# Six softmax buffers instead of four and eight, another hand-written order of all steps, and a setup that turns x ahead of three weights

## The chip, the cores and the metric

The kernel runs on one NeuronCore of a Trainium2 chip. The time is that of one execution on the device, in microseconds (us). The kernel before was timed in three runs.

## The reference, cut to what matters

For each of 128 images (128 rows of 512 features, and a 128x128 adjacency matrix) two layers follow each other, each with a residual and a layer norm:

```python
# layer 0: graph attention, softmax over axis 1
alpha = einsum('bno,bmo->bnm', x @ wq0, x @ wk0)
alpha = softmax(maximum(alpha, 0) * (adj != 0), axis=1)
x = layernorm(x + einsum('bnm,bmo->bno', alpha, x @ weight))
# layer 1: masked attention, 16 heads of 32
q, k, v = heads(x @ Wq + bq), heads(x @ Wk + bk), heads(x @ Wv + bv)
s = where(adj == 0, -inf, q @ k.T / sqrt(32))
x = layernorm(x + merge(softmax(s) @ v) @ Wo + bo)
```

## The kernel before, in words

Every product runs as three float16 matmuls over a high and a low part of each operand (`split_product`), so ScalarE writes the high part of each result ("hi") and VectorE the low part ("lo"). Layer 0 uses one matrix A = wq0 wk0^T, which the setup computes.

The images go through in 32 groups of four. A group is cut into named steps: `t` (A times x, four jobs of 12 matmuls), `alpha` (two jobs), `z` (four small jobs, x times the attention p0), `g` (times weight, one job for each image, then residual and statistics), `norm0` and `y_parts` (layer norm and hi/lo), `yT` (DMA transpose), `q`, `k` (four jobs each), `v` (one for each image), `S` (the scores of an image's 16 heads, in four banks), then for each of 16 softmax units (four of an image, four heads each) `sm` (mask and maximum, VectorE), `exp` (ScalarE), `rc` (reciprocal, VectorE), `nm` (normalize, GpSimd), `P` (hi on ScalarE, lo on VectorE), `pT` (DMA transpose) and `PV`; then for each image `o` (evacuate `pv_bank`), `fin` (times Wo, residual, statistics) and `norm1` (layer norm; on SyncE the store).

The order of the steps of each engine is written out by hand in five lists, `PE_ORDER`, `ACT_ORDER`, `DVE_ORDER`, `POOL_ORDER` and `SP_ORDER`. An entry is (step, number, age): in period p the list handles group p minus age. `schedule` unrolls a list into 32 periods and their rims. Each engine takes its list strictly in order, and each step waits on semaphores for what it reads and for the buffers that it writes. Any wait thus holds all later steps of that engine, DMA issues of SyncE included.

Seven PSUM banks form a ring (`RING`). The jobs take the next bank in the order of `PE_ORDER`, and `S` takes four at once. A job waits until the job seven turns before it has been evacuated: for a front job until its lo part is out, for a bank of `S` until that bank's `sm` is done. The eighth bank, `pv_bank`, takes all `PV` and is freed by `o`.

The part of `PE_ORDER` around the longest gap is, before and after alike:

```python
("v", 3), ("PV", 0..3), ("S", 3), ("fin", 0), ("v", 0), ("q", 0), ("k", 0), ("k", 1), ("k", 2)
```

Here `v` 3 to `fin` 0 are of one group and `v` 0 to `k` 2 of the next. Before, four `PV` and then `q` 1 follow; after, `q` 1 follows at once.

The setup of the kernel before loads wq0 and wk0, turns them on TensorE, and multiplies them (L378) while ScalarE and VectorE split five other weights (L492, L576). Then come A's parts, a product of bv and Wo (L384) and its sum into `bo_all`. All engines wait for `setup_done` to reach 10, and only then is x split and turned and `t` of group 0 begun.

Of the kernel before, what the change touches and what calls it, by code (L numbers as in the profile page):

```python
# [32 lines left out]
SM_BUFS = 8  # L33
# [72 lines left out]
def count(g, per_group, k):  # L106
    return g * per_group + k


def graph_layers(nc, x, adj, w0, wq0, wk0, wq, bq, wk, bk, wv, bv, wo, bo, out):  # L110
    groups = x.shape[0] // GB
    pe_steps, act_steps, dve_steps, pool_steps, sp_steps = (
        schedule(order, groups) for order in (PE_ORDER, ACT_ORDER, DVE_ORDER, POOL_ORDER, SP_ORDER))
# [18 lines left out]
    with ExitStack() as ctx:
# [73 lines left out]
        setup_done = sem("setup_done")
        x_loaded = [sem(f"x_loaded{b}") for b in range(GB)]
# [564 lines left out]
```

## Time and profile before

| | |
|---|---|
| median of three runs | 2528.19 us (2526.74 to 2529.77) |
| the profiled execution's own time | 2528.38 us |
| its span, first to last instruction | 2526.6 us |
| busy share | PE 96%, DVE 83%, ACT 78%, POOL 50% |
| mean granted TensorE clock | 0.993 |

PE is TensorE, PEld its weight loads, DVE VectorE, ACT ScalarE, POOL GpSimd and SP SyncE, the queue that issues all DMAs. The profiled execution takes 1.8 us more than its span. A difference of 0.2%, about 5 us, can be told from none.

### The profile page before, as it was taken

To read this page: it belongs to the slowest core of one execution; us is meant where nothing else is said; L and a number is where in the kernel's file an instruction comes from. 1 tells how busy PE (TensorE), PEld (TensorE's weight loads), DVE (VectorE), ACT (ScalarE), POOL (GpSimd) and SP (SyncE) were. 2 spreads that over 40 slices of the span, in tenths; PEclk is the share of its full clock that TensorE was granted. 3 is DMA by queue.
4 is the path that set the end of the run, shared out by engine and by line. 5 is a ranking of instruction groups with operands and counts; after the bars stand their busy time and mean duration, and the time that the engine had idled before them with its cause. 6 is when DMAs were issued, how large, how long until landed. Compare 5 with 4: busy or idle time off the path is not lost.

```text
span 2526.6 us, 69988 instructions
## 1 busy us (share of the span) xinstructions
PE 2426.7 (96%) x24648; PEld 1248.1 (49%) x24648; DVE 2094.5 (83%) x7508; ACT 1959.1 (78%) x6286; POOL 1268.5 (50%) x1800
## 2 busy tenths in 40 slices
PE   6899999999999999999999999999999999999996
PEld 3445555445555445555455555455555455554452
DVE  4588888888888888888888888888888888888887
ACT  3478778788778788778788778887787887787877
POOL 0254544554544554544555545555545555545555
PEclk9999999999999999999999999999999999999998
DMA  5256655666656655655666656665556765665646
GB/s 164 61 100 120 120 105 114 131 117 121 118 106 113 130 116 117 122 105 112 134 116 117 117 105 114 133 121 108 120 108 116 132 122 104 116 115 116 128 90 118
DMA packets 888046, 293.22 MB, mean 116 GB/s; under 512 B 834832, under 2 KB 851216, under 8 KB 887696
## 3 DMA queue, kind: packets, MB, share of 16 engines
q1 hardware_dynamic: 887696, 288.75, 58.7%
q8 instruction: 196, 3.21, 0.5%
q14 instruction: 154, 1.26, 0.2%
HBM read 49.55 MB, written 33.55 MB: 33 GB/s over the span
## 4 chain that ended last, share of the span: by engine, by line
PE 63%; DVE 9%; ACT 8%; POOL 8%; issue 5%; DMA 5%; SPq 1%; ACTq 0%; POOLq 0%; DVEq 0%
PE ring L362 58%; ACT e L551 4%; PE pv_bank L472 3%; DVE sm L679 3%; DMA pT<-p_p 3%; POOL y_p L731 2%; PE ring L460 2%; DVE ln L661 2%; POOL ln L725 2%; DVE y_sb L658 2%; DMA yT<-y_p 1%; POOL yb L745 1%; ACT p_p L559 1%; POOL ln L727 1%; ACT y_sb L529 1%
## 5 line engine op out<-in xcount | busy, mean ns | idle before, releaser
L735 POOL TENSOR_TENSOR e<-e,einv 128x512 f32<-128x512 f32 x512 | 585.9, 1155 | 968.9 <-DVE einv L690 968.5
L551 ACT ACTIVATE e<-sm,nmax 128x128 f32<-128x128 f32 x2048 | 790.0, 389 | 7.7 <-DVE nmax L679 7.7
L576 DVE SCALAR_TENSOR_TENSOR p_p<-e,p_p 128x512 f16<-128x512 f32 x512 | 447.6, 880 | 52.1 <-ACT p_p L559 48.6
L679 DVE CUSTOM_DVE_ANT_0 sm<-ring,maskb 128x128 f32<-128x128 f32 x2048 | 460.5, 281 | 32.9 <-PE ring L460 32.0
L559 ACT ACTIVATE p_p<-e 128x512 f16<-128x512 f32 x512 | 314.3, 621 | 186.5 <-DMA pT<-p_p 136.3
L362 PE MATMUL ring<-W_O,oT 128*128 128x512 f16 x1536 | 356.9, 382 | 36.1 <-DVE oT L576 35.5
L551 ACT ACTIVATION_READ_ACCUMULATOR e<-sm,nmax 128x1 f32 x2048 | 386.5, 189 | 0.0
L362 PE MATMUL ring<-xT,W_A 128*128 128x512 f16 x1536 | 349.8, 381 | 10.6 <-DMA xT<-x_p 10.5
L362 PE MATMUL ring<-yT,W_Q 128*128 128x512 f16 x1536 | 347.4, 379 | 9.9 <-DMA yT<-y_p 8.2
L362 PE MATMUL ring<-W_V,yT 128*128 128x512 f16 x1536 | 348.9, 380 | 4.7 <-DMA yT<-y_p 4.6
L362 PE MATMUL ring<-W,bT 128*128 128x512 f16 x1536 | 342.0, 379 | 2.0 <-DVE bT L576 2.0
L362 PE MATMUL ring<-yT,W_K 128*128 128x512 f16 x1536 | 341.9, 379 | 0.0
L362 PEld LDWEIGHTS ring<-W_O,oT 128*128 128x128 f16 x1536 | 148.3, 98 | 217.9 <-DVE oT L576 41.8
L362 PEld LDWEIGHTS ring<-yT,W_Q 128*128 128x128 f16 x1536 | 145.6, 98 | 194.0 <-issue 23.8
L362 PEld LDWEIGHTS ring<-yT,W_K 128*128 128x128 f16 x1536 | 148.9, 98 | 184.8 <-issue 8.5
L362 PEld LDWEIGHTS ring<-W_V,yT 128*128 128x128 f16 x1536 | 149.1, 98 | 180.6 <-DMA yT<-y_p 5.7
L362 PEld LDWEIGHTS ring<-xT,W_A 128*128 128x128 f16 x1536 | 145.1, 98 | 187.5 <-issue 13.5
L362 PEld LDWEIGHTS ring<-W,bT 128*128 128x128 f16 x1536 | 147.6, 98 | 179.3 <-DVE bT L576 2.5
L529 ACT ACTIVATE y_sb<-y_sb,ln 128x512 f32<-128x512 f32 x128 | 104.1, 813 | 155.1 <-POOL ln L727 155.0
L667 DVE SCALAR_TENSOR_TENSOR qk<-ring,bqk,qk 128x512 f16<-128x512 f32 x256 | 181.6, 743 | 37.2 <-ACT qk L506 36.8
L504 ACT ACTIVATE bT<-ring 128x512 f16<-128x512 f32 x256 | 151.3, 591 | 72.1 <-PE ring L362 63.1
L745 POOL TENSOR_TENSOR yb<-y_sb,bo_all 128x512 f32<-128x512 f32 x128 | 178.2, 1392 | 52.2 <-DVE z_sb L699 52.1
(83 smaller groups left out, 3336.5 us busy)
## 6 DMA issues: line engine op xcount, KB each, us to landing
x_sb<-in_x SPq DMA_DIRECT2D x128, 256.0 KB, 2.6
out_x<-z_sb SPq DMA_DIRECT2D x128, 256.0 KB, 2.9
adj_i<-in_adj SPq DMA_DIRECT2D x32, 256.0 KB, 2.9
pT<-p_p SPq DMA_TRANSPOSE x512, 3.3
xT<-x_p SPq DMA_TRANSPOSE x128, 2.9
yT<-y_p SPq DMA_TRANSPOSE x128, 2.9
y_sb<-in_L_gnn_wq SPq DMA_DIRECT2D x1, 1024.0 KB, 5.5
yb<-in_L_gnn_wk SPq DMA_DIRECT2D x1, 1024.0 KB, 7.7
```

The costliest lines, as they stand in the source:

```text
L362: mm = pe.matmul(bank, left(a), right(b), start=(k == 0 and n == 0), stop=(k == of - 1 and n == 2))
L460: mm = pe.matmul(s_bank(g, k, r)[:, t * P:(t + 1) * P], qk[rows, 0, a, t, tok], qk[rows, 1, b, t, tok], start=(n == 0), stop=(n == 2))
L472: mm = pe.matmul(pv_bank[h * DH:(h + 1) * DH, quad * P:(quad + 1) * P], v_p[:, a, n, cols], pT[:, k % PT_BUFS, b, h, :], start=(m == 0), s ...
L504: i = act.activation(dst, src, ACT.Copy, scale=scale)
L529: act.activation(y_sb[:, k, :], y_sb[:, k, :], ACT.Identity, bias=ln0[:, k, 10:11], scale=ln0[:, k, 9:10]).then_inc(y_ready, 1)
L551: act.activation(e1[:, count(g, STEPS, k) % E_BUFS, h, :], sm[:, count(g, STEPS, k) % SM_BUFS, h, :], ACT.Exp, scale=-1.0, bias=nmax[:, co ...
L559: act.activation(p_p[:, count(g, STEPS, k) % P_BUFS, HI, :], e1[:, count(g, STEPS, k) % E_BUFS, :, :].rearrange("p h m -> p (h m)"), ACT.C ...
L576: return dve.scalar_tensor_tensor(out=dst, in0=src, scalar=scale, in1=hi, op0=ALU.mult, op1=ALU.subtract)
L667: dve.scalar_tensor_tensor(out=qk[:, n, LO, k, :], in0=front_bank(g, what, k)[:, :], scalar=bqk[:, n, k:k + 1], in1=qk[:, n, HI, k, :], op ...
L679: last = dve.tensor_tensor_reduce(out=sm[:, count(g, STEPS, k) % SM_BUFS, h, :], in0=s_bank(g, n, quad)[:, h * P:(h + 1) * P], in1=maskb[: ...
L735: pool.tensor_tensor(e1[:, n, :, :], e1[:, n, :, :], einv[:, n, :].unsqueeze(2).to_broadcast([P, 4, P]), ALU.mult).then_inc(e_normed, 1)
L745: pool.tensor_tensor(yb[:, k, :], y_sb[:, k, :], bo_all[:, :], ALU.add).then_inc(yb_ready, 1)
```

## The change

Three constants, all five order lists, and the setup are changed. The arithmetic is the same, and so are the instructions of each step.

- `SM_BUFS` goes from 8 to 6, `P_BUFS` and `PT_BUFS` from 4 to 6.
- In the lists, `PV` 4 to 7 move from between `k` 2 and `q` 1 to just ahead of `S` 0, `PV` 8 to 11 from behind `S` 0 to ahead of `S` 1, and `t` 1 to 3 stand between `S` 0 and `S` 1. The other engines' lists are rearranged to match; x is split and turned earlier in the period, and `S` 3's last `sm` (15) stands last in `DVE_ORDER`.
- The setup has no common barrier. x of group 0 and its adjacency are loaded right behind wq0 and wk0, split and turned behind two weights' loads and ahead of the other three; each weight has a semaphore value of its own that its first reader waits for. `W_K`, `W_V` and `W_O` are split between `t`'s evacuations of group 0, and the product of bv and Wo stands behind `alpha`.
- Counting by group is replaced by helpers (`image`, `softmax`, `pair`) that allow groups of other sizes; `LAST_GROUPS` is empty, so all groups stay at four.

```diff
-SM_BUFS = 8
+SM_BUFS = 6
-P_BUFS = 4
-PT_BUFS = 4
+P_BUFS = 6
+PT_BUFS = 6
 PE_ORDER = [
-    ("S", 0, 1), ("PV", 8, 2), ("PV", 9, 2), ("PV", 10, 2), ("PV", 11, 2), ("t", 1, 0), ("S", 1, 1), ("t", 2, 0),
-    ("t", 3, 0), ("fin", 2, 2), ("alpha", 0, 0), ("alpha", 1, 0), ("v", 1, 1), ("v", 2, 1), ("z", 0, 0), ("z", 1, 0),
...
-    ("PV", 4, 1), ("PV", 5, 1), ("PV", 6, 1), ("PV", 7, 1), ("q", 1, 0), ("k", 3, 0), ("q", 2, 0), ("q", 3, 0),
-    ("fin", 1, 1), ("t", 0, -1),
+    ("k", 2, 1), ("q", 1, 1), ("k", 3, 1), ("q", 2, 1), ("q", 3, 1), ("t", 0, 0), ("PV", 4, 2), ("PV", 5, 2),
+    ("PV", 6, 2), ("PV", 7, 2), ("S", 0, 1), ("t", 1, 0), ("t", 2, 0), ("t", 3, 0), ("PV", 8, 2), ("PV", 9, 2),
+    ("PV", 10, 2), ("PV", 11, 2), ("S", 1, 1), ("alpha", 0, 0), ("alpha", 1, 0), ("fin", 1, 2), ("v", 1, 1),
+    ("fin", 2, 2), ("z", 0, 0), ("z", 1, 0), ("z", 2, 0), ("z", 3, 0), ("v", 2, 1), ("PV", 12, 2), ("PV", 13, 2),
...
 ACT_ORDER = [
+    ("exp", 10, 2), ("norm1", 3, 3), ("x_parts", 3, 0), ("P", 8, 2), ("P", 9, 2), ("exp", 11, 2), ("q", 0, 1),
+    ("k", 0, 1), ("exp", 12, 2), ("P", 10, 2), ("k", 1, 1), ("P", 11, 2), ("k", 2, 1), ("v", 0, 1), ("exp", 13, 2),
...
+    ("y_parts", 2, 0), ("v", 3, 1), ("o", 0, 1), ("norm0", 3, 0), ("y_parts", 3, 0), ("exp", 8, 1), ("exp", 9, 1),
+    ("x_parts", 2, -1), ("P", 7, 1),
 DVE_ORDER = [
-    ("rc", 8, 1), ("mask_size", 0, 0), ("v", 3, 1), ("P", 6, 1), ("P", 7, 1), ("x_parts", 0, -1), ("sm", 12, 1),
-    ("rc", 9, 1), ("sm", 13, 1), ("sm", 14, 1), ("rc", 10, 1), ("P", 8, 1), ("sm", 15, 1), ("mask", 0, 0),
...
+    ("mask", 0, 1), ("P", 11, 2), ("v", 0, 1), ("q", 0, 1), ("k", 0, 1), ("rc", 13, 2), ("k", 1, 1), ("rc", 14, 2),
...
+    ("x_parts", 0, -1), ("P", 5, 1), ("o", 0, 1), ("x_parts", 1, -1), ("P", 6, 1), ("rc", 8, 1), ("v", 3, 1),
+    ("mask_size", 0, 0), ("x_parts", 2, -1), ("sm", 12, 1), ("rc", 9, 1), ("P", 7, 1), ("sm", 13, 1),
+    ("x_parts", 3, -1), ("rc", 10, 1), ("sm", 14, 1), ("P", 8, 1), ("P", 9, 1), ("rc", 11, 1), ("fin", 0, 1),
+    ("rc", 12, 1), ("P", 10, 1), ("sm", 15, 1),
 SP_ORDER = [
+    ("pT", 13, 1), ("pT", 14, 1), ("norm1", 0, 1), ("pT", 15, 1), ("pT", 0, 0), ("pT", 1, 0), ("load", 0, -2),
+    ("norm1", 1, 1), ("pT", 2, 0), ("load", 1, -2), ("pT", 3, 0), ("load", 2, -2), ("load", 3, -2), ("yT", 0, -1),
+    ("yT", 1, -1), ("yT", 2, -1), ("yT", 3, -1), ("norm1", 2, 1), ("pT", 4, 0), ("pT", 5, 0),
```

The setup, on SyncE, ScalarE and VectorE:

```diff
+            for b in range(sizes[0]):
+                sp.dma_start(x_sb[:, 0, b, :], x[b, :, :]).then_inc(x_loaded[0][b], 16)
+            load_weight(0, w0)
+            load_weight(1, wq)
+            for b in range(sizes[0]):
+                x_turn(b, 0)
+            load_weight(2, wk)
+            load_weight(3, wv)
...
+            weight_hi(0)
+            product_hi(0)
+            weight_hi(1)
+            for t in range(1, KT):
+                product_hi(t)
-            act.wait_ge(setup_done, SETUP)
...
                 elif what == "t":
+                    front_lo(bT[:, LO, k, 0:toks], bT[:, HI, k, 0:toks])
+                    if g == 0 and k < 3:
+                        weight_lo(2 + k)
+                    elif g == 0:
+                        biases()
```

## Rows read from the trace of the kernel before

**Rows 1.** The waits of engine PE: us in total, times, longest.

```profile
PE ring L362 <- DVE oT L576: 35.5, 36, 2.8
...
PE ring L362 <- DMA yT<-y_p: 12.9, 20, 4.6
...
PE pv_bank L472 <- DMA pT<-p_p: 9.1, 10, 2.3
```

**Rows 2.** The timeline of PE in a plain period: start, us, what, idle before.

```profile
988.48 2.76 PE L362 MATMUL ring<-W_O,oT 128*128 128x512 f16 x12 [0.89 <-DVE oT L576]
...
994.01 2.75 PE L362 MATMUL ring<-yT,W_Q 128*128 128x512 f16 x12 [0.18 <-issue]
...
996.75 7.93 PE L362 MATMUL ring<-yT,W_K 128*128 128x512 f16 x36
...
1015.77 2.75 PE L362 MATMUL ring<-W_O,oT 128*128 128x512 f16 x12
...
1018.36 2.75 PE L362 MATMUL ring<-xT,W_A 128*128 128x512 f16 x12
...
1021.04 0.85 PE L460 MATMUL ring<-qk 32*128 32x128 f16 x48
...
1022.61 2.76 PE L362 MATMUL ring<-xT,W_A 128*128 128x512 f16 x12
```

**Rows 3.** PE's timeline, `fin` 0 of the first and last full period, of the last group.

```profile
229.35 2.76 PE L362 MATMUL ring<-W_O,oT 128*128 128x512 f16 x12 [0.89 <-DVE oT L576]
...
2435.01 2.76 PE L362 MATMUL ring<-W_O,oT 128*128 128x512 f16 x12 [0.89 <-DVE oT L576]
...
2488.38 2.76 PE L362 MATMUL ring<-W_O,oT 128*128 128x512 f16 x12 [0.93 <-DVE oT L576]
```

**Rows 4.** The timeline of the setup and the first group, all engines.

```profile
16.20 13.97 PE L378 MATMUL ring<-qk 128*128 128x512 f32 x32 [0.83 <-ACT qk L489]
...
22.30 2.29 DVE L576 SCALAR_TENSOR_TENSOR W_K<-yT,W_K 128x2048 f16<-128x2048 f32 x1
...
25.43 1.91 ACT L492 ACTIVATE W_O<-sm 128x2048 f16<-128x2048 f32 x1 [2.17 <-DMA sm<-in_L_gnn_Wo]
...
35.50 2.19 ACT L513 ACTIVATE x_p<-x_sb 128x512 f16<-128x512 f32 x4 [4.69 <-DVE bo_all L599]
...
36.95 5.38 SPq L330 DMA_TRANSPOSE xT<-x_p  x4
...
43.96 12.79 PE L362 MATMUL ring<-xT,W_A 128*128 128x512 f16 x48 [9.69 <-DMA xT<-x_p]
...
58.16 2.85 PE L362 MATMUL ring<-bT,xT 128*128 128x128 f16 x48 [1.42 <-DVE bT L576]
...
64.69 4.47 PE L362 MATMUL ring<-p,x_p 128*128 128x128 f16 x48 [3.68 <-DVE p L576]
...
70.58 10.53 PE L362 MATMUL ring<-W,bT 128*128 128x512 f16 x48 [1.42 <-DVE bT L576]
```

**Rows 5.** The timeline around the next `fin` 0: DVE, PE and ACT.

```profile
1049.33 0.28 DVE L679 CUSTOM_DVE_ANT_0 sm<-ring,maskb 128x128 f32<-128x128 f32 x1
...
1049.54 0.28 DVE L679 CUSTOM_DVE_ANT_0 sm<-ring,maskb 128x128 f32<-128x128 f32 x1
...
1064.24 2.76 PE L362 MATMUL ring<-W_O,oT 128*128 128x512 f16 x12 [0.90 <-DVE oT L576]
...
1064.91 0.63 ACT L538 ACTIVATE y_p<-y_sb 128x512 f16<-128x512 f32 x1
```

**Rows 6.** Groups by line and shape: busy us, mean ns of one, idle before.

```profile
L551 ACT ACTIVATE e<-sm,nmax 128x128 f32<-128x128 f32 x2048 | 790.0, 389 | 7.7 <-DVE nmax L679 7.7
...
L735 POOL TENSOR_TENSOR e<-e,einv 128x512 f32<-128x512 f32 x512 | 585.9, 1155 | 968.9 <-DVE einv L690 968.5
...
L559 ACT ACTIVATE p_p<-e 128x512 f16<-128x512 f32 x512 | 314.3, 621 | 186.5 <-DMA pT<-p_p 136.3 <-POOL e L735 48.2
...
L576 DVE SCALAR_TENSOR_TENSOR p_p<-e,p_p 128x512 f16<-128x512 f32 x512 | 447.6, 880 | 52.1 <-ACT p_p L559 48.6
```

More of the change, by code:

```diff
@@ L94, with group_sizes, taken, schedule @@
 HI_JOBS = ("t", "z", "q", "k", "v")
-def schedule(order, groups):
+IMAGE_STEPS = ("load", "x_parts", "xT", "g", "norm0", "y_parts", "yT", "residual1", "v", "S", "o", "fin", "norm1")
+PAIR_STEPS = ("alpha", "p0", "p0r")
+SOFTMAX_STEPS = ("exp", "sm", "P", "rc", "nm", "pT", "PV")
+def group_sizes(images):
+    return [GB] * ((images - sum(LAST_GROUPS)) // GB) + list(LAST_GROUPS)
+def taken(what, k, size):
+    if what in IMAGE_STEPS:
+        return k < size
+    if what in PAIR_STEPS:
+        return 2 * k < size
+    if what in SOFTMAX_STEPS:
+        return k < QUADS * size
+    return True
+def schedule(order, sizes):
     ages = [age for _, _, age in order]
-    return [(what, k, p - age) for p in range(min(ages), groups + max(ages)) for what, k, age in order if 0 <= p - age < groups]
+    return [(what, k, p - age) for p in range(min(ages), len(sizes) + max(ages)) for what, k, age in order
+            if 0 <= p - age < len(sizes) and taken(what, k, sizes[p - age])]
 def numbered(steps, jobs):
     return {step: n for n, step in enumerate(s for s in steps if s[0] in jobs)}
-def count(g, per_group, k):
-    return g * per_group + k
 def graph_layers(nc, x, adj, w0, wq0, wk0, wq, bq, wk, bk, wv, bv, wo, bo, out):
-    groups = x.shape[0] // GB
+    images = x.shape[0]
+    sizes = group_sizes(images)
+    first = [sum(sizes[:g]) for g in range(len(sizes))]
     pe_steps, act_steps, dve_steps, pool_steps, sp_steps = (
-        schedule(order, groups) for order in (PE_ORDER, ACT_ORDER, DVE_ORDER, POOL_ORDER, SP_ORDER))
+        schedule(order, sizes) for order in (PE_ORDER, ACT_ORDER, DVE_ORDER, POOL_ORDER, SP_ORDER))
     job_at = numbered(pe_steps, FRONT_JOBS)
@@ L127, in graph_layers, with image, softmax, pair @@
             holders += [("sm", QUADS * k + r, g) for r in range(QUADS)]
-    x_d = x.rearrange("(g b) n d -> g b n d", b=GB)
-    adj_d = adj.rearrange("(g b) n m -> g n b m", b=GB)
-    out_d = out.rearrange("(g b) n d -> g b n d", b=GB)
+    def image(g, k):
+        return first[g] + k
+    def softmax(g, k):
+        return QUADS * first[g] + k
+    def pair(g, k):
+        return first[g] // 2 + k
+    def place(i):
+        g = max(n for n in range(len(sizes)) if first[n] <= i)
+        return g, i - first[g]
     with ExitStack() as ctx:
@@ L191, in graph_layers @@
         pv_bank = ps("pv_bank")
-        w_loaded = [sem(f"w_loaded{n}") for n in range(6)]
+        w_loaded = [sem(f"w_loaded{n}") for n in range(7)]
         bias_loaded = sem("bias_loaded")
@@ L205, in graph_layers @@
         bo_added = sem("bo_added")
[L206 to L207 removed]
+        w_split = sem("w_split")
+        wa_split = sem("wa_split")
+        bo_full = sem("bo_full")
+        bo_ready = sem("bo_ready")
+        x_loaded = [[sem(f"x_loaded{n}_{b}") for b in range(GB)] for n in range(X_BUFS)]
         adj_loaded = sem("adj_loaded")
@@ L320, in step @@
             def step(what, k, g):
+                if what in ("load", "adj", "xT") and g == 0:
+                    return
                 if what == "load":
@@ L436, in step @@
                     if k == 0:
-                        for b in range(GB):
-                            pe.wait_ge(yT_turned[b], count(g, 16, 16))
+                        for b in range(sizes[g]):
+                            pe.wait_ge(yT_turned[b], 16 * (g + 1))
+                        if g == 0:
+                            pe.wait_ge(w_split, WQ_READY if what == "q" else WK_READY)
                     bank = bank_for()
@@ L501, in front_hi @@
                     act.wait_ge(f_full, jobs_done(g, what, k))
-                    src = front_bank(g, what, k)[:, :]
+                    src = front_bank(g, what, k)[:, 0:dst.shape[1]]
                     if bias is None:
@@ L507, in front_hi @@
                     i.then_inc(f_hi, 1)
+                toks = sizes[g] * P
+                if what == "x_parts" and g == 0:
+                    return
                 if what == "x_parts":
-                    act.wait_ge(x_loaded[k], count(g, 16, 16))
-                    if k == 0 and g:
+                    act.wait_ge(x_loaded[g % X_BUFS][k], 16 * (g // X_BUFS + 1))
+                    if k == 0:
                         act.wait_ge(f_full, jobs_done(g - 1, "z", KT - 1))
@@ L567, in step @@
+                    if image(g, k) >= OT_BUFS:
+                        before, slot = place(image(g, k) - OT_BUFS)
+                        act.wait_ge(f_full, jobs_done(before, "fin", slot))
                     act.activation(oT[:, k % OT_BUFS, HI, :, :].rearrange("p t n -> p (t n)"), pv_bank[:, :], ACT.Copy,
@@ new lines, in adj_to_mask, with biases @@
+            def adj_to_mask(g):
+                dve.wait_ge(adj_loaded, 16 * (g + 1))
+                wait(dve, mask_ready, image(g, 0))
+                wait(dve, adjT_turned, 16 * g)
+                dve.tensor_scalar(adj01[:, 0:sizes[g], :], adj_i[:, 0:sizes[g], :], 0, None, ALU.not_equal).then_inc(adj01_ready, 1)
+            def biases():
+                dve.wait_ge(bias_loaded, 112)
+                dve.wait_ge(consts_ready, 1)
+                dve.tensor_scalar(bqk[:, :, :], bqk[:, :, :], PROJ, None, ALU.mult).then_inc(bias_ready, 1)
+                for t in range(KT):
+                    dve.tensor_scalar(bv_all[:, t, :], ident[:, :], 0.0, bvc[:, t:t + 1], ALU.mult, ALU.add).then_inc(bv_ready, 1)
@@ new lines, in _, with bias_sum @@
+            for b in range(sizes[0]):
+                x_lo(b)
+            adj_to_mask(0)
+            weight_lo(0)
+            product_lo(0)
+            weight_lo(1)
+            for t in range(1, KT):
+                product_lo(t)
+            def bias_sum():
+                dve.wait_ge(bo_full, 1)
+                dve.tensor_tensor(bo_all[:, :], pv_bank[:, :], bo_all[:, :], ALU.add).then_inc(bo_added, 1)
+                dve.wait_ge(bo_added, 1)
+                dve.tensor_scalar(bo_all[:, :], bo_all[:, :], X_SCALE, None, ALU.mult).then_inc(bo_ready, 1)
@@ L604, in front_lo @@
                     dve.wait_ge(f_hi, his_done(g, what, k))
-                    lo_part(dst, front_bank(g, what, k)[:, :], scale, hi).then_inc(f_free, 1)
+                    lo_part(dst, front_bank(g, what, k)[:, 0:dst.shape[1]], scale, hi).then_inc(f_free, 1)
+                size, toks = sizes[g], sizes[g] * P
                 if what == "adj01":
-                    dve.wait_ge(adj_loaded, count(g, 16, 16))
-                    wait(dve, mask_ready, count(g, GB, 0))
-                    wait(dve, adjT_turned, count(g, 16, 0))
@@ L621, in step @@
-                    dve.scalar_tensor_tensor(out=two(e0[:, pair, :]), in0=front_bank(g, what, k)[:, 0:2 * P], scalar=0.0,
-                                             in1=two(adjT[:, pair, :]), op0=ALU.max, op1=ALU.mult).then_inc(f_free, 1)
+                    dve.wait_ge(adjT_turned, 16 * (g + 1))
+                    dve.scalar_tensor_tensor(out=two(e0[:, both, :]), in0=front_bank(g, what, k)[:, 0:2 * P], scalar=0.0,
+                                             in1=two(adjT[:, both, :]), op0=ALU.max, op1=ALU.mult).then_inc(f_free, 1)
@@ L646, in step @@
                                              op0=ALU.mult, op1=ALU.mult).then_inc(keys_big, 1)
                 elif what == "mask":
-                    dve.wait_ge(keys_big, count(g, 1, 1))
-                    wait(dve, sm_ready, count(g, STEPS, 0))
-                    for n in range(GB):
+                    dve.wait_ge(keys_big, g + 1)
+                    wait(dve, sm_ready, softmax(g, 0))
+                    for n in range(size):
                         dve.tensor_scalar(maskb[:, n, :], adj01[:, n, :], 1.0, keys[:, 2, n:n + 1],
```

306 lines of the change are left out of this document (165 added, 141 removed), and 52 rows, old and new, of tables (ACT_ORDER, DVE_ORDER, PE_ORDER, POOL_ORDER).

## The prediction

> **What bounds the kernel now.** I read the page first, then PE's waits, then PE's timeline of one period from the middle, then `fin` 0 of the first and last full period, and last the first 90 us. PE is busy 96% of the span, so only its pitch and its gaps can give time. In all, its waits for the low part of oT come to 35.5 us, those for yT to 12.9 and those of `PV` for pT to 9.1 [rows 1]. The plain period goes from `fin` 0 at 988.48 to `fin` 0 at 1064.24, 75.76 us [rows 2, 5]. In it PE stands 0.89 us ahead of `fin` 0, since `PV` 3 must be evacuated by ScalarE and then VectorE while only `S` 3 covers it, and 0.18 us ahead of `q` 0. From 229.35 to 2435.01 there are 29 periods of 76.06 us in the mean [rows 3], 0.30 us more than the plain one, 8.6 us in all: some periods have extra waits for yT, pT or p0. Ahead of all this stands a setup of 43.96 us in which PE does its last useful product at 30.2 and then waits 9.69 us, and a first group that is one serial chain (`alpha` at 58.16, `z` at 64.69, `g` at 70.58) [rows 4]. Behind it the last group needs 38.2 us from its `fin` 0 (2488.38) to the end of the span (2526.6) [rows 3], with ScalarE and VectorE as the limit.
>
> **The setup.** The A product ends at 16.20 + 13.97 = 30.17 [rows 4]; its way up to there isn't changed, since the loads of wq0 and wk0 are still first. `t` 0 can follow on its heels if x is turned. ScalarE splits x behind the copies of k0, from 16.1 on; before, the first turn was issued 36.95 - 35.50 = 1.45 us after the split began and the turns had landed 7.01 us after that (43.96), so now x is turned at 16.1 + 1.45 + 7.01 = 24.6, with 5.6 us to spare. `t` 0 is 12 matmuls at 2.59 us (1015.77 to 1018.36 [rows 2]): from 30.2 to 32.8. If the granted clock were low there, as it was for the first `t` before (12.79 us for 48 matmuls against 10.4 at the full pitch [rows 4]), it would cost 2.4 us, but now PE comes straight from a product. Then the weight splits stand in the chain. W_K's high part runs from 33.4 to 35.3 (1.91 us, as W_O's), and from there VectorE has three weights' low parts at 2.29 and three low parts of `t` at about 0.7: 35.3 + 6.9 + 2.1 = 44.3 [rows 4]. That is when `alpha` starts, against 58.16: 13.8 us earlier. The loads of the three weights are issued behind the turns, at about 23. Before, everything up to Wo, 7 MB, had landed by 25.4, some 3.6 us for each MB [rows 4], so Wo is there at about 34, before its split at 38.6. The product of bv and Wo lies behind `alpha`, where PE waited 3.68 us for p0 anyway [rows 4]; without that cover it costs the 3.7 us of its eight recorded matmuls, as 43.96 - 9.69 - 30.57 bounds them. `z` of the first group took 4.47 us with the clock down after that wait, so up to 1.6 us more may come back; the new wait of some 4 us ahead of `alpha` may lose the same, and I take nothing for both. From `alpha` to the first full period the steps are the same. **Setup: -13.8.**
>
> **The period.** No instruction of a step is added or removed, so the change is in the waits. (1) `PV` 4 to 7 join `S` 0 and `PV` 8 to 11 join `S` 1, so there are four stretches of small matmuls and not five. A job ahead of such a stretch takes 1018.36 to 1021.04 = 2.68, not 2.59 [rows 2]: 0.09 for each change of shape, 31 times, **-2.8**. (2) `q` 0 to `k` 0 takes 2.74, not 2.59 [rows 2], a wait hidden in the row: `k` 0 takes the bank that `sm` 12 frees. `sm` 12 now has fewer steps of VectorE ahead of it, so 0.15 for some 30 periods goes, **-4.5**; in periods where yT was late instead, it is in the next term. (3) Of the 8.6 us of irregular waits, the part that is pT's should go. `PV` 4 to 7 and 8 to 11 come some 10 us later behind their turns, and six buffers let ScalarE's `P` (186.5 us idle, 136.3 of it for pT [rows 6]) run ahead. I take half, **-4**, between nothing and 8.6. SyncE now has `norm1` 1 behind a `load` that waits for `g` 0, so `fin` 3's wait for the store may rise by under 1 us; behind it on VectorE is `g` 2, which has that room. With `PT_BUFS` at 6, `pT` 10 waits for `PV` 4, and the x turns stand ahead of it, so nothing that PE needs soon is behind it. `SM_BUFS` at 6 never binds: `sm` 14 needs `exp` 8, many steps back.
>
> (4) The 0.89 us ahead of `fin` 0 stay: `PV` 0 to 3, `S` 3 and `fin` 0 are in the same order, and `pv_bank` is one bank as before. The Trainium skill, Perfetto Trace Analysis, section Identifying Performance Opportunities, says that a gap which repeats on the engine that should be full can mean too few buffers in SBUF or PSUM for the next tile. By that rule the added buffers would take 0.89 x 31 = 27.6 us more away (a rival, below); by the row the releaser is the evacuation of a bank, which no new buffer touches.
>
> (5) The new orders make other places tight. The tightest is `q` 1, which takes the bank that `sm` 15 frees, and `sm` 15 is now last, behind `rc` 12 and `P` 10. Let T be the start of `fin` 0. `q` 0 starts at T + 5.53 (994.01 - 988.48), and `q` 1 four jobs later, T + 15.9 [rows 2]. ScalarE ends `y_parts` 3 at T + 1.3 (1064.91 + 0.63 - 1064.24 [rows 5]). Then it has, up to `P` 10, five `exp` of 4 x 0.389 (7.8), four `P` of 0.62 (2.5) [rows 6], two `x_parts` of 2.19 / 4 (1.1 [rows 4]), and one norm and two evacuations, which I estimate at the size of a `P`, 1.9: T + 14.6. VectorE then has `P` 10, 0.88 [rows 6], and `sm` 15, three pitches of 0.21 and 0.28 [rows 5]: T + 16.4. So `q` 1 would wait 0.5 us. It is up to 1.16 more if `P` 7 waits for an `nm` behind GpSimd's `fin` 3 [rows 6]; it is nothing if `g` 3 gets through VectorE earlier, which has one `P` (0.88) less ahead of it than before. Two further places have a few tenths of room: `alpha` behind `t` 3 (`PV` 8 to 11 and `S` 1 cover it with 1022.61 - 1021.04 = 1.57 us [rows 2], against the 1.42 us chain that the same hand-over showed at 58.16 [rows 4]) and `z` 1 behind `sm` 7. Bounds for the whole: 0 and 1.7 us a period; I take 0.2, as the gain on VectorE nearly covers the 0.5, **+6** for 30 periods.
>
> **The end.** At `fin` 0 of the last group both orders have `exp` 8 next on ScalarE and the same steps after it. I take 0, with 3 us to either side. **The sum**, against the profiled execution's own 2528.4 (1.8 over its span): 2528.4 - 13.8 - 2.8 - 4.5 - 4 + 6 = 2509.3. The median of the three runs is 0.2 below that execution, so 2509.
>
> **The rivals.** (A) The forecast: the setup's gain, and a period a little shorter, 2509 (2502 to 2519). (B) The orders run as they stand with no new wait: all 8.6 us of irregular waits go and term 5 is nothing, 2528.2 - 13.8 - 2.8 - 4.5 - 8.6 = 2498.5. For it: the pT waits have slack of several us now. Against it: VectorE is busy 83%, and p0's and yT's waits hang on it. (C) The other side: `q` 1 waits for `sm` 15 in each period by the upper part of its bounds. At 1.2 us this is 36 us in place of 6, 2509 + 30 = 2539. It decides from 0.8 us on, where the four gains, 25 us, are used up over 31 periods; over 1.0 us the kernel is slower by more than 0.2%. For it: the walk above gives 0.5 without the relief. Against it: the relief is a step that has left VectorE's way. (D) The setup's gain is half lost, since the weights' loads come late behind the turns or the biases' small loads hold VectorE: 2509 + 7 = 2516; what speaks against it is that the loads have 4 us of room. (E) More buffers take away the repeating gap ahead of `fin` 0 too: 2509 - 27.6 = 2481. That is the rule's result; the row speaks against it.
>
> **Chances.** A 0.50, B 0.17, C 0.15, D 0.15, E 0.03. The range has to leave out at most 2 in 10: E, the far part of B, and most of C, so 2496 to 2528. A's own range is 2502 to 2519. Faster by over 0.2% (0.2%, 5 us, is about what a measurement can tell from no change) is below 2523: A, B, D and E give 0.85, less some 0.03 for their tails, 0.82. C at 0.8 to 1.0 us gives within 0.2%, with those tails: 0.07. The rest of C, 0.11, is slower.
>
> **What would show it.** `alpha` of the first group near 44.3, and `t` 0 near 30.2 with no wait for xT. Between full periods' `fin` 0, 75.5 to 76.0 us. The 0.89 us ahead of `fin` 0 still there; `PV`'s waits for pT gone; `q` 0 to `k` 0 at 2.59; a wait of `q` 1 for `sm` (DVE nmax) of 0 to 0.5 us. I am wrong if that last wait is over 0.8 us, if `alpha` or `z` 1 waits in most periods, or if `t` 0 of the first group starts after 35.

## The result, and the profile after

The changed kernel takes 2533.03 us in the median of 17 runs (2531.21 to 2534.93), the kernel before 2528.19 us in 17 runs beside it (2525.96 to 2531.08). The ratio is 1.0019, with a 95% interval of 1.0012 to 1.0027: it is some 4.8 us slower, at the edge of what can be told from no change, where 19 us faster was forecast. The profiled execution has a span of 2531.3 us against 2526.6, at a granted TensorE clock of 0.994 against 0.993, so the 4.7 us are not the clock's.

First TensorE's waits after the change (us in total, times, longest), which answer to [rows 1]:

```profile
PE ring L413 <- DVE oT L665: 33.5, 34, 2.9
PE ring L413 <- DMA yT<-y_p: 27.4, 31, 4.9
PE pv_bank L538 <- DVE oT L665: 9.8, 1, 9.8
PE ring L413 <- DVE nmax L800: 9.5, 27, 0.4
PE pv_bank L538 <- DMA pT<-p_p: 6.4, 4, 2.4
```

The wait for yT has more than doubled, from 12.9 us in 20 places to 27.4 in 31, one for nearly each group. A wait for nmax (the bank of `q` 1, freed by `sm` 15) is there 27 times. The waits for pT are down to four, all of them behind the last full period. The 9.8 us wait is a single one, in the last group.

Next TensorE's timeline over one plain period, which answers to [rows 2, 5]:

```profile
978.82 2.76 PE L413 MATMUL ring<-W_O,oT 128*128 128x512 f16 x12 [0.80 <-DVE oT L665]
...
984.96 2.75 PE L413 MATMUL ring<-yT,W_Q 128*128 128x512 f16 x12 [0.79 <-DMA yT<-y_p]
987.54 7.93 PE L413 MATMUL ring<-yT,W_K 128*128 128x512 f16 x36
995.84 2.76 PE L413 MATMUL ring<-yT,W_Q 128*128 128x512 f16 x12 [0.36 <-DVE nmax L800]
...
1055.22 2.76 PE L413 MATMUL ring<-W_O,oT 128*128 128x512 f16 x12 [0.65 <-DVE oT L665]
...
1061.36 2.75 PE L413 MATMUL ring<-yT,W_Q 128*128 128x512 f16 x12 [0.78 <-DMA yT<-y_p]
1063.94 7.93 PE L413 MATMUL ring<-yT,W_K 128*128 128x512 f16 x36
```

From `fin` 0 at 978.82 to `fin` 0 at 1055.22 it is 76.40 us; before it was 75.76. The row of `q` 0 has 0.78 idle where before it had 0.18. The row of `q` 1 has 0.36 idle where before there was none. A wait costs more than the idle time printed beside it, though: from 987.54 to 995.84 it is 8.30 us, and the three jobs of `k` that stand there take 3 x 2.59 = 7.77 at their pitch, so 0.53 us are lost, 0.16 of it inside the row ahead. (A job's last matmul drains some 0.16 us longer than the next job needs to start on its heels: 2.75 against 2.59.)

TensorE's timeline at the ends of the run of full periods and in the last group, which answers to [rows 3]:

```profile
211.91 2.76 PE L413 MATMUL ring<-W_O,oT 128*128 128x512 f16 x12 [1.08 <-DVE oT L665]
...
2437.62 2.76 PE L413 MATMUL ring<-W_O,oT 128*128 128x512 f16 x12 [0.65 <-DVE oT L665]
...
2494.92 2.76 PE L413 MATMUL ring<-W_O,oT 128*128 128x512 f16 x12 [1.36 <-DVE oT L665]
...
2511.51 1.47 PE L538 MATMUL pv_bank<-pT,v_p 128*32 128x128 f16 x48 [9.81 <-DVE oT L665]
```

The sum over the whole span now closes. The first full period begins at 211.91, not 229.35: **-17.4**. The 29 periods take 2225.7 us, not 2205.7: **+20.0**, 76.75 each against 76.06. From there `fin` 0 of the last group follows after 57.3 us, not 53.4, and the end after 36.4, not 38.2: **+2.1**. Together +4.7. The setup's gain came, more of it than forecast, and the periods gave all of it back.

Last the timeline of the setup and the first group, TensorE but for the turns of x, which answers to [rows 4]:

```profile
6.27 3.65 PE L422 MATMUL ring<-ident,y_sb 128*128 128x128 f32 x16 [6.27 <-DMA y_sb<-in_L_gnn_wq]
...
13.01 13.97 PE L429 MATMUL ring<-qk 128*128 128x512 f32 x32 [0.94 <-ACT qk L557]
...
14.12 6.25 SPq L350 DMA_TRANSPOSE xT<-x_p  x4
...
26.82 10.52 PE L413 MATMUL ring<-xT,W_A 128*128 128x512 f16 x48
...
40.58 4.48 PE L413 MATMUL ring<-bT,xT 128*128 128x128 f16 x48 [3.25 <-DVE bT L665]
...
48.75 2.85 PE L413 MATMUL ring<-p,x_p 128*128 128x128 f16 x48 [0.19 <-DVE p L665]
...
53.02 10.53 PE L413 MATMUL ring<-W,bT 128*128 128x512 f16 x48 [1.42 <-DVE bT L665]
```

`t` 0 follows the A product with no wait for xT and at the full pitch (10.52 us for 48 matmuls), as forecast. The A product itself begins 3.2 us earlier than before. `alpha`, behind a wait of 3.25 us, took 4.48 us where it took 2.85 before, at a granted clock of 0.62 of the full one (40.5 to 45.0).

### The profile page after: what moved, and what is told of

It is laid out like the page before. It is cut to its first block, busy times and chain, and to the rows that moved or that the text cites. A ratio compares the mean times of both kernels' runs of the same rounds, so it can differ in the third digit from the quotient of the medians.

```text
span 2531.3 us, 70004 instructions
## 1 busy us (share of the span) xinstructions
PE 2422.5 (96%) x24648; PEld 1248.9 (49%) x24648; DVE 2098.4 (83%) x7508; ACT 1935.0 (76%) x6286; POOL 1249.4 (49%) x1800
## 4 chain that ended last, share of the span: by engine, by line
PE 56%; POOL 16%; ACT 10%; DVE 7%; issue 6%; DMA 5%; SPq 0%; DVEq 0%; ACTq 0%; POOLq 0%
PE ring L413 50%; POOL y_p L851 6%; ACT e L639 5%; DMA out_x<-z_sb 4%; PE pv_bank L538 3%; POOL ln L845 3%; PE ring L524 2%; DVE sm L800 2%; POOL ln L843 2%; ACT p_p L649 2%; POOL yb L867 2%; DVE p_p L665 1%; POOL ln L842 1%; POOL e L855 1%; DVE z_sb L820 1%
## 5 line engine op out<-in xcount | busy, mean ns | idle before, releaser
L855 POOL TENSOR_TENSOR e<-e,einv 128x512 f32<-128x512 f32 x512 | 570.6, 1120 | 841.2 <-DVE einv L811 837.4
L639 ACT ACTIVATE e<-sm,nmax 128x128 f32<-128x128 f32 x2048 | 791.0, 392 | 14.1 <-DVE p_p L665 12.9
L665 DVE SCALAR_TENSOR_TENSOR p_p<-e,p_p 128x512 f16<-128x512 f32 x512 | 438.7, 862 | 37.3 <-ACT p_p L649 37.1
L639 ACT ACTIVATION_READ_ACCUMULATOR e<-sm,nmax 128x1 f32 x2048 | 392.8, 192 | 0.0
L413 PE MATMUL ring<-W_V,yT 128*128 128x512 f16 x1536 | 354.2, 380 | 4.9 <-DMA yT<-y_p 4.9
L413 PE MATMUL ring<-xT,W_A 128*128 128x512 f16 x1536 | 342.1, 379 | 0.0
L867 POOL TENSOR_TENSOR yb<-y_sb,bo_all 128x512 f32<-128x512 f32 x128 | 162.9, 1273 | 270.8 <-DVE z_sb L820 270.8
L583 ACT ACTIVATE qk<-ring,bqk 128x512 f16<-128x512 f32 x256 | 170.8, 677 | 116.7 <-PE ring L413 116.7
```

Source lines behind the costliest of these rows:

```text
L413: mm = pe.matmul(bank, left(a), right(b), start=(k == 0 and n == 0), stop=(k == of - 1 and n == 2))
L583: i = act.activation(dst, src, ACT.Identity, bias=bias, scale=scale)
L639: act.activation(e1[:, softmax(g, k) % E_BUFS, h, :], sm[:, softmax(g, k) % SM_BUFS, h, :], ACT.Exp, scale=-1.0, bias=nmax[:, softmax(g, k ...
L665: return dve.scalar_tensor_tensor(out=dst, in0=src, scalar=scale, in1=hi, op0=ALU.mult, op1=ALU.subtract)
L855: pool.tensor_tensor(e1[:, n, :, :], e1[:, n, :, :], einv[:, n, :].unsqueeze(2).to_broadcast([P, 4, P]), ALU.mult).then_inc(e_normed, 1)
L867: pool.tensor_tensor(yb[:, k, :], y_sb[:, k, :], bo_all[:, :], ALU.add).then_inc(yb_ready, 1)
```

## Why yT and sm 15 come late

Three engines meet behind `fin` 0. These are the rows of the period above, around 1055.22 (T below): GpSimd and VectorE (two two-operand steps each), then SyncE's issue of the fourth turn.

```profile
1055.09 1.69 POOL L851 TENSOR_TENSOR y_p<-y_sb,y_p 128x512 f16<-128x512 f32 x1
...
1056.73 1.61 POOL L851 TENSOR_TENSOR y_p<-y_sb,y_p 128x512 f16<-128x512 f32 x1
...
1055.08 0.68 DVE L665 SCALAR_TENSOR_TENSOR x_p<-x_sb,x_p 128x512 f16<-128x512 f32 x1
1055.67 1.65 DVE L665 SCALAR_TENSOR_TENSOR p_p<-e,p_p 128x512 f16<-128x512 f32 x1
...
1058.37 1.23 SPq L393 DMA_TRANSPOSE yT<-y_p  x1
```

GpSimd's `y_parts` takes 1.16 us when VectorE does something else, and VectorE's `P` or `x_parts` 0.68. Here they block each other one after the other: `x_parts` 1 (to 1055.76) holds `y_parts` 2, `y_parts` 2 (to 1056.78) holds `P` 6, and `P` 6 (to 1057.32) holds `y_parts` 3, which ends at 1058.34, T + 3.12, and is turned from 1058.37 on. Before, only the `P` behind `o` 0 met `y_parts` 2; `y_parts` 3 took 1.16 us from 1065.62 and ended at T + 2.54. The rest to T + 6.14 against T + 5.53, where `q` 0 starts, is the turn. But T itself isn't the same place in the two kernels, as `fin` 0 stands 0.24 us closer behind `PV` in this period. To count from `PV` 0 instead, these are its rows, those of `o` 0 on ScalarE and that of `q` 0, before, with those of the `P` behind `o` 0 and of `y_parts` 3; then `PV` 0 and `o` 0 after:

```profile
1061.71 0.85 PE L472 MATMUL pv_bank<-pT,v_p 128*32 128x128 f16 x48
...
1062.88 0.58 ACT L567 ACTIVATE oT<-pv_bank 128x512 f16<-128x512 f32 x1
...
1064.10 1.59 DVE L576 SCALAR_TENSOR_TENSOR p_p<-e,p_p 128x512 f16<-128x512 f32 x1
...
1065.62 1.16 POOL L731 TENSOR_TENSOR y_p<-y_sb,y_p 128x512 f16<-128x512 f32 x1 [0.48 <-ACT y_p L538]
...
1069.78 2.75 PE L362 MATMUL ring<-yT,W_Q 128*128 128x512 f16 x12 [0.19 <-DMA yT<-y_p]
```

```profile
1052.93 0.85 PE L538 MATMUL pv_bank<-pT,v_p 128*32 128x128 f16 x48
...
1053.84 0.60 ACT L656 ACTIVATE oT<-pv_bank 128x512 f16<-128x512 f32 x1
```

`q` 0 then starts after 8.07 us before and after 8.43 (at 1061.36) now. So 0.36 of the 0.60 us is a later yT, and the other 0.24 is time that was saved ahead of `fin` 0 and is now waited for at `q` 0.

The rows of GpSimd and VectorE agree with what the Trainium skill says (SBUF — State Buffer, "SBUF: two separate sides"): VectorE, in an instruction with two inputs in SBUF, and GpSimd take a shared pair of ports for a whole instruction each, and the later of the two is held until the first is done.

VectorE's rows up to `q` 1 at 995.84 in the first of the two periods (T = 978.82):

```profile
993.09 0.18 DVE L811 RECIPROCAL einv<-esum 128x4 f32<-128x4 f32 x1 [0.60 <-ACT e L639]
993.61 1.32 DVE L665 SCALAR_TENSOR_TENSOR p_p<-e,p_p 128x512 f16<-128x512 f32 x1 [0.34 <-ACT p_p L649]
994.86 0.28 DVE L800 CUSTOM_DVE_ANT_0 sm<-ring,maskb 128x128 f32<-128x128 f32 x1
...
995.49 0.28 DVE L800 CUSTOM_DVE_ANT_0 sm<-ring,maskb 128x128 f32<-128x128 f32 x1
```

`rc` 12 waits for `exp` 12, `P` 10 takes 1.32 us beside a GpSimd `nm`, and `sm` 15 ends at T + 16.95. The walk ahead of the run gave T + 16.4. `q` 1 would be due at T + 15.9 with yT on time and at T + 16.5 with it late, and starts at T + 17.0. So the two delays overlap: by these rows, with `sm` 15 where it is, a punctual yT alone would give nothing at all (no run tried it alone).

The theory under test: the setup is worth some 20 us; the new orders lose it through these two places, 0.60 and 0.52 us a period, and the first is the mutual blocking of GpSimd and VectorE. Rivals: the buffer counts are to blame, the gain of the setup is smaller than the trace of one execution suggests, or the end of the list costs it.

## The experiments

Each kernel was timed beside the kernel before, whose medians there were 2527.5 to 2528.4 us. The "plain period" is one without extra waits, about the shortest of the 29.

**The new setup with the old orders, and with the buffers of either kernel.**

```diff
 # changed kernel: the five *_ORDER lists are those of the kernel before
-SM_BUFS = 6; P_BUFS = 6; PT_BUFS = 6
+SM_BUFS = 8; P_BUFS = 4; PT_BUFS = 4      # e1 alone; e2 keeps 6, 6, 6
```

> The new setup with the five order lists and the buffer counts of before. Theory (the setup is a gain of its own and the period of the new lists is the loss): alpha of the first group starts at about 40.6 us, as in the changed kernel, 17.6 earlier than before, the periods are those of before (76.06 us in the mean between fin 0 of full periods), and the whole is 17 to 18 us faster, ratio 0.993. Rival (what the setup gains is given back later, by the splits that now stand between the first evacuations): under 10 us faster.

> The new setup and the old lists, with six buffers each of sm, P and pT in place of 8, 4 and 4. Theory (the lists lose, the buffers do not): within 5 us of the same kernel with the old buffers, and rather faster: ScalarE's idle time ahead of P for pT, 136 us before, nearly gone, and some of the irregular waits of PE with it, 0 to 5 us. Rival (the buffers are the loss, since sm with 6 holds VectorE or the turns run at other times): some 20 us slower than that kernel, about 2531.

Measured: 2508.19 us with 8/4/4 (ratio 0.9924, 0.9911 to 0.9936) and 2504.17 us with six each (0.9906, 0.9891 to 0.9922). The full periods take 76.00 and 75.90 us in the mean, the plain one 75.74 and 75.75. So the setup alone is worth 20 us in the time, and six buffers each don't hurt; the intervals of the two overlap, so a gain from them isn't shown. With six each, the changed kernel differs from e2 in its lists alone: they cost all of the loss, 29 us. And the gap ahead of `fin` 0 stands as before in e2's timeline (25.2 us in 29 places with four buffers, 24.5 with six):

```profile
1272.14 2.76 PE L413 MATMUL ring<-W_O,oT 128*128 128x512 f16 x12 [0.88 <-DVE oT L665]
```

(The opposite, the new lists with four buffers of P and pT, wasn't tried: they ask for pT 4 to 7 and more ahead of `PV` 4.)

**sm 15 ahead of rc 12 and P 10.**

```diff
-    ("rc", 12, 1), ("P", 10, 1), ("sm", 15, 1),
+    ("sm", 15, 1), ("rc", 12, 1), ("P", 10, 1),
```

> The changed kernel with one step moved: on VectorE sm 15 stands ahead of rc 12 and P 10. Theory: q 1 no longer waits for sm 15, which costs 0.36 us of idle time and 0.16 of drain in 29 of its periods, 15 us in all; the wait for yT ahead of q 0 stays at 0.78 us. The kernel is then 12 to 15 us faster than the changed one, about 2517. Rival (PE only waits elsewhere, since VectorE or ScalarE paces the period): the idle time turns up ahead of another job and the time is within 3 us of 2533.

Measured: 2519.8 us (0.9968, 0.9955 to 0.998), 13 less than the changed kernel. TensorE's timeline of the next period of this kernel:

```profile
1056.07 2.75 PE L413 MATMUL ring<-yT,W_Q 128*128 128x512 f16 x12 [0.78 <-DMA yT<-y_p]
1058.65 7.93 PE L413 MATMUL ring<-yT,W_K 128*128 128x512 f16 x36
1066.42 2.75 PE L413 MATMUL ring<-yT,W_Q 128*128 128x512 f16 x12
```

`q` 1 now stands 7.77 us behind `k` 0, three jobs to the hundredth; the plain period is 75.88, 0.52 less, and 76.25 in the mean. The wait for yT is as it was. Term 5 was thus worth 13 to 15 us and not 6.

**x_parts 1 and P 6 behind rc 8, v 3 and mask_size.**

```diff
-    ("o", 0, 1), ("x_parts", 1, -1), ("P", 6, 1), ("rc", 8, 1), ("v", 3, 1), ("mask_size", 0, 0),
+    ("o", 0, 1), ("rc", 8, 1), ("v", 3, 1), ("mask_size", 0, 0), ("x_parts", 1, -1), ("P", 6, 1),
```

> The changed kernel with VectorE's x_parts 1 and P 6 moved behind rc 8, v 3 and mask_size, so that no VectorE instruction with two SBUF tensor sources runs beside GpSimd's y_parts 3. Theory (yT is late because y_parts 3 and P 6 run at the same time and both take longer, 1.64 against 1.16 and 1.65 against 0.68 us): y_parts 3 takes 1.16 us, the wait ahead of q 0 falls from 0.78 to 0.2 to 0.35 us, and the kernel gains 10 to 15 us, unless the later sm 12 to 15 lengthen q 1's wait. Rival (yT is late because ScalarE gets to norm0 and y_parts 3 late, or because of the DMA queue): the wait ahead of q 0 stays over 0.6 us.

Measured: 2566.39 us (1.0151, 1.0138 to 1.0165), a miss by far in the time. Its `y_parts` 3 in GpSimd's timeline, then `q` 0 and `q` 1 of the same period in TensorE's, and TensorE's total for `q` 1's wait:

```profile
992.36 1.15 POOL L851 TENSOR_TENSOR y_p<-y_sb,y_p 128x512 f16<-128x512 f32 x1 [0.47 <-ACT y_p L622]
```

```profile
996.79 2.75 PE L413 MATMUL ring<-yT,W_Q 128*128 128x512 f16 x12 [0.61 <-DMA yT<-y_p]
...
1009.02 2.76 PE L413 MATMUL ring<-yT,W_Q 128*128 128x512 f16 x12 [1.48 <-DVE nmax L800]
```

```profile
PE ring L413 <- DVE nmax L800: 49.5, 49, 1.8
```

`y_parts` 3 fell to 1.15 us as meant. The wait of `q` 0 is 0.61 in this period, but 0.35 or less in 14 of the 29, and 12.7 us over all of them where the changed kernel has 21.2. So that part of the theory held. But `rc` 8 reads `exp` 8, which ScalarE does only behind `y_parts` 3. VectorE stood idle for 3.08 us at it, and all that was behind it came later, `sm` 15 last. A step that waits was put ahead of two that need not: the kernel became 33 us slower, though it waits 8.5 us less for yT.

**sm 12 ahead of P 6.** The rest of `S` 3 is due early, reads PSUM and waits for nothing, so it can fill the time. In the new orders, on top of `sm` 15:

```diff
-    ("o", 0, 1), ("x_parts", 1, -1), ("P", 6, 1), ("rc", 8, 1), ("v", 3, 1), ("mask_size", 0, 0), ("x_parts", 2, -1), ("sm", 12, 1),
+    ("o", 0, 1), ("v", 3, 1), ("sm", 12, 1), ("x_parts", 1, -1), ("P", 6, 1), ("rc", 8, 1), ("mask_size", 0, 0), ("x_parts", 2, -1),
```

and in the old orders with six buffers (e2):

```diff
-    ("x_parts", 0, -1), ("sm", 12, 1),
+    ("sm", 12, 1), ("x_parts", 0, -1),
```

> The kernel with sm 15 moved (about 2520 us), and on VectorE v 3 and sm 12, which read PSUM, moved between o 0 and x_parts 1 and P 6, so that VectorE is not idle and yet has no instruction with two SBUF tensor sources beside GpSimd's y_parts 3. Theory: y_parts 3 takes 1.16 us and not 1.64, the wait ahead of q 0 falls from 0.78 to 0.3 to 0.5 us with no new wait of q 1, the plain period from 75.9 to 75.4 to 75.6, and the whole gains 8 to 14 us, about 2509. Rival (a position later in VectorE's list costs as much as it gives, as when P 6 and x_parts 1 alone were moved): PE waits for VectorE elsewhere and the period stays at 75.9 or rises.

> The new setup, old lists and six buffers (2504 us), with sm 12 moved ahead of x_parts 0 on VectorE. Theory of the hidden wait (k 0 waits some 0.15 us for the bank of sm 12, which the row shows only as 2.74 in place of 2.59 us from q 0 to k 0): q 0 to k 0 takes 2.59, the plain period falls from 75.75 to 75.60, and the whole gains 2 to 5 us, 2500 to 2502. Rival (the wait is only shifted to k 1 or to yT): the period stays at 75.75 and the time within 1 us.

Measured: 2516.18 us (0.9956, 0.9943 to 0.9968) and 2502.81 us (0.9904, 0.9891 to 0.9918). In the first, `P` 6 still met `y_parts` 3 (1.46 us), and `q` 0 waited 0.65 to 0.67 in most periods. That is 3.6 us less than with `sm` 15 alone where 8 to 14 were expected, and as the intervals overlap, the time doesn't show even that; the full periods are 4.6 us shorter in the traces. In the second the plain period fell from 75.75 to between 75.6 and 75.7. That is the 0.15 us hidden ahead of `k` 0; but over the whole kernel it is 1.4 us, which can't be told from nothing.

**Both first x_parts behind sm 12.** This takes VectorE's two-operand steps out of `y_parts` 2's and 3's way.

```diff
-    ("x_parts", 0, -1), ("P", 5, 1), ("o", 0, 1), ("v", 3, 1), ("sm", 12, 1), ("x_parts", 1, -1),
+    ("P", 5, 1), ("o", 0, 1), ("v", 3, 1), ("sm", 12, 1), ("x_parts", 0, -1), ("x_parts", 1, -1),
```

> As the kernel with v 3 and sm 12 moved ahead of P 6, and x_parts 0 moved behind them too, away from GpSimd's statistics of image 3, which take 0.51 us where they ran in 0.19 alone. Theory (the chain to yT is late by what GpSimd's instructions lose beside VectorE's two-source ones): norm0 3 starts 0.3 to 0.6 us earlier, and the wait ahead of q 0 falls to 0.2 to 0.3 us; 3 to 8 us faster than that kernel, about 2503. Rival (ScalarE's order, not GpSimd, sets norm0 3): no difference.

Measured: 2503.64 us (0.9906, 0.9893 to 0.992), 12.5 us less than without this edit, where 3 to 8 were expected, and 29 us less than the changed kernel. (The expected total, 2503, came true by luck: it was counted from the 2509 that the kernel before this edit was to reach.) Two successive periods in TensorE's timeline, and SyncE's issue of the last turn in the second:

```profile
968.06 2.76 PE L413 MATMUL ring<-W_O,oT 128*128 128x512 f16 x12 [0.67 <-DVE oT L665]
...
973.67 2.75 PE L413 MATMUL ring<-yT,W_Q 128*128 128x512 f16 x12 [0.26 <-DMA yT<-y_p]
...
1043.43 2.76 PE L413 MATMUL ring<-W_O,oT 128*128 128x512 f16 x12 [0.68 <-DVE oT L665]
```

```profile
1046.50 1.31 SPq L393 DMA_TRANSPOSE yT<-y_p  x1
```

The wait for yT is 0.26 in the first. Such periods take 75.1 to 75.4 us, where the plain period of the other kernels is 75.6 or more. In 14 of the 29 periods there is no wait for yT at all, and over all of them it is 8.3 us, against 21.2 in the changed kernel. In the second it is 0.78 again, for another reason: `y_parts` 3 ended as early (T + 2.37), but SyncE was busy until 1046.45 with the issues ahead (two took 3.88 us from 1042.57 on), so the turn went out 0.7 us after its data were there. Behind the blocking stands SyncE's queue. The ends of this kernel take more than those of e2, so the times are alike though its periods are shorter in the mean (75.72 us against 75.90).

**One joint wait for wq0 and wk0**, as the kernel before had it, on top of e2.

```diff
             pe.wait_ge(consts_ready, 1)
+            pe.wait_ge(w_loaded[6], 16)
```

> The new setup, old lists and six buffers (2504 us), with one more wait: TensorE starts the setup's transposes only when wq0 and wk0 are both there, as in the kernel before. Theory (3.2 us of the setup's gain come from the separate waits, the rest from x being turned early and the splits behind t): the first transpose starts at 9.1 and not 6.3, alpha of the first group is 3 us later, and the whole is 3 us slower, about 2507. Rival (the early transposes gain nothing, since the loads or ScalarE's copies set the A product's start): within 1 us of 2504.

Measured: 2508.54 us (0.993, 0.9916 to 0.9943), 4.4 more than e2; the intervals just touch, so the rows have to tell. In TensorE's timeline of this kernel:

```profile
9.42 3.65 PE L423 MATMUL ring<-ident,y_sb 128*128 128x128 f32 x16 [9.42 <-DMA yb<-in_L_gnn_wk]
```

The first turn starts at 9.42 in place of 6.39, the A product at 16.20 (as in the kernel before) in place of 13.87, `alpha` at 43.77 in place of 41.45. So 2.3 us of the setup's gain, and 3.2 in the changed kernel, whose A product began at 13.01, come from a thing that the prediction didn't price: TensorE turns wq0 while wk0 is still on its way.

**The end.** In the last group alone, `o` 1 on ScalarE ahead of `exp` 13, and on VectorE ahead of `P` 12; once in the changed kernel, once on top of f4.

```diff
+    last = len(sizes) - 1
+    for steps, ahead_of in ((act_steps, ("exp", 13, last)), (dve_steps, ("P", 12, last))):
+        steps.remove(("o", 1, last))
+        steps.insert(steps.index(ahead_of), ("o", 1, last))
```

> The changed kernel, with the evacuation of pv_bank for the second image (o 1) moved up in the last group alone: on ScalarE ahead of exp 13, on VectorE ahead of P 12. In all other groups nothing is changed. Theory 1: the 9.81 us that PV 8 to 11 of the last group wait for oT come from the place of o 1 behind exp 15 and P 13, and the chain from there (fin 1, fin 2, the stores) sets the end; some of these 9.81 us come back, so the kernel is 2 to 5 us faster than the changed one, 2528 to 2531. Theory 2: ScalarE's last exp and P set the end by themselves, and TensorE's wait only fills time: the 9.81 us become waits for pT of the same length, and the time stays within 1 us of 2533.

> The kernel in which sm 15, sm 12 and both first x_parts were moved on VectorE (2503.6 us), with the same move of o 1 in the last group alone. Theory 1: 2 to 5 us faster than without the move, 2498.5 to 2501.5, which would be the fastest kernel so far. Theory 2: within 1 us of 2503.6. The periods up to the last group must be as they were in either case.

Measured: 2533.03 us (1.0019, 1.001 to 1.0028) and 2503.35 us (0.9899, 0.9885 to 0.9912): neither can be told from its parent, so theory 1 fell. In the first, TensorE's 9.81 us wait became one of 6.88, and new waits for pT (1.61) took up part of the rest; its way from the last group's `fin` 0 to the end is 35.1 us, not 36.4. What sets the end is thus not shown by a run. In the trace of the changed kernel the chain that ended last runs through ScalarE's `exp` and `P` up to 2510.20, and only from there through `o` 1 and `fin`.

## Why the prediction was wrong, step by step

- **Setup, -13.8: right in its mechanism, too small.** The barrier went, and `t` 0 follows the A product at the full pitch. `alpha` begins at 40.58, where 44.3 was forecast. "Its way up to there isn't changed" was the slip: it is 3.2 us shorter, by the separate waits (f3). The product of bv and Wo did lie in `alpha`'s shadow. `z` took 2.85 us in place of 4.47 and `alpha` 4.48 in place of 2.85, so the two effects of the clock that I took as nothing together did cancel. (In e2's trace `alpha` took 2.85 us behind the same wait, so the lower clock doesn't follow such a wait every time.) By the first full period it was 17.4 us.
- **(1) Change of shape, -2.8: agrees.** The four other differences of the plain period add up to 0.73 and the whole is 0.64, which leaves -0.09. No run isolated it.
- **(2) The wait hidden ahead of k 0, -4.5: right.** `q` 0 to `k` 0 is 2.58 us; f2 shows the same in the old orders.
- **(3) Irregular waits, -4: wrong.** The waits for pT went out of the 29 full periods as said, but there they had been only 1.8 us in three places, of the 9.1 in [rows 1]; half of 8.6 was never pT's. The waits of `z` for p0 (2.6 us) and of `t` for xT (0.8) went too. Yet the mean period is still 0.35 us over the plain one (0.30 before), 1.4 us in all the other way, as new irregular waits stand ahead of `fin` 0.
- **(4) The gap ahead of fin 0 stays: nearly.** In the plain period it is 0.65 in place of 0.89, which is -7 us by that period alone. It isn't 0.65 throughout: over the 29 periods TensorE stands 28.2 us there, against 25.4 before, up to 2.90 in one place, and the difference is in (3). The 0.24 us aren't the buffers' doing: e2 has six of each and the old gap's order, and its full periods gained 0.1. Before, `o` 0 stood behind `y_parts` 2 on ScalarE and began 1.17 us after `PV` 0 (1061.71 to 1062.88); now it begins 0.91 us after (1052.93 to 1053.84), behind `v` 3. The releaser that I named was right, but I took its whole time for a chain, and by these rows 0.26 us of it was a place in a list; no run moved `o` 0 alone. The same place can cost: ahead of the wait of 2.90 us, `o` 0 began 3.17 us after `PV` 0 (1513.86 to 1517.03), behind ScalarE's steps for two images. Rival E fell. The Trainium skill (Perfetto Trace Analysis, Identifying Performance Opportunities) says that a repeating gap can mean too few buffers. For the softmax buffers that wasn't so here, as these runs show.
- **(5) q 1 behind sm 15, +6: the mis-sized term.** The walk gave 0.5 us and I took 0.2, since VectorE was to be a `P` earlier. The runs show 0.52, 15 us in 29 periods, and 13 by e3. The relief didn't reach `sm` 15: `rc` 12 stands ahead of it and waits for ScalarE, so time won earlier on VectorE is lost there. Rival C named this place, but put it at 1.2 us.
- **yT, not in the sum: +0.60 a period, 17 us.** This is the step that failed. (0.24 of the 0.60 is what (4) gave; the later yT itself is 0.36 in the plain period, and f4, which takes the blocking away, brings TensorE's waits for yT in the periods from 21.2 us back to 8.3.) Term 5 took `q` 0 at T + 5.53 from the period before and let only `q` 1 be late, though `x_parts` 1 and `P` 6 stand right where GpSimd does `y_parts` 2 and 3. The row that gives it away was in the profile: the `P` behind `o` 0 had 1.59 us in the timeline of the kernel before, where its neighbours took 0.66. I used the mean of the group, 0.88 [rows 6], and so lost sight of it.
- **The end, 0 +- 3: within its bounds,** +2.1.

In short: (5) and yT came to +32 us where I had +6, the setup to -17.4 where I had -13.8, (3) and (4) together to -6 where I had -4, the end to +2, and (1) and (2) were about as forecast. The 26 us too much on the one side outweigh the 5 or 6 on the other.

## What to carry to other kernels

When a list of steps is reordered, walk each pair of engines that share a resource through the new order, and not only each engine's own queue: where two-operand steps of VectorE and GpSimd meet, the later one is longer by what is left of the first (here 1.16 us became 1.69, and 0.68 became 1.65). Of two late arrivals on one chain only the later counts, so price them together, and read a step's relief only as far as the next wait in its list. And before a step is moved ahead, ask what it reads: e4 put a waiting step in front and the kernel became 33 us slower. Of the kernels run here the new setup with the old orders and `sm` 12 first (2502.8 us) and the new orders with `sm` 15, `sm` 12 and the x_parts moved (2503.4 to 2503.6) are the fastest, 1% below both kernels. They can't be told from each other, nor from e2 (2504.2).

## What the hardware showed beside this

- Even one-column steps are caught by the blocking: GpSimd's statistics steps of 0.19 us (L842, L843) take 0.51 and 0.52 at 1053.12 and 1053.71, beside `x_parts` 0 and `P` 5 on VectorE.
- SyncE's issue of one yT turn takes 1.23 us at the least, 1.28 in the median, and up to 2.87 in the f4 kernel.
- After waits in the last group the granted clock was at the lower of its two levels (1.2 GHz) in one execution: the last `fin` of the g1 kernel took 5.30 us, in the changed kernel 2.76. The rows are of TensorE's timeline and of the busy time by stretch (the granted clock is the third figure from the end).

```profile
2490.19 5.30 PE L417 MATMUL ring<-W_O,oT 128*128 128x512 f16 x12 [1.43 <-DVE oT L669]
```

```profile
2490.10:2495.50 5.40, 5.30 (x12) 1.64 (x12) 0.04 (x1) 0.82 (x2) 0.48 (x2) 0.50 0.25 97
```
